# Buffers laid out anew, the first spline tile in halves, another order of instructions, and v of the last image pair convolved by VectorE

**Profiler page.** The page is one execution under the profiler, slowest core; times in us unless marked ns, Lnnn a source line. Parts: engine busy times, 40 slices in busy tenths (PEclk is TensorE's granted clock), DMA queues, the critical chain, the costliest instruction groups (busy, mean ns, idle before and its releaser), DMA issues.

```text
span 404.9 us, 3415 instructions
## 1 busy us (share of the span) xinstructions
PE 379.0 (94%) x1090; PEld 189.0 (47%) x1090; DVE 338.0 (83%) x470; ACT 311.9 (77%) x390; POOL 15.9 (4%) x21
## 2 busy tenths in 40 slices
PE   3899989969976999999999999999999999999996
PEld 2323545348744444554544455545444444443442
DVE  4798999996989693987796897977797989799992
ACT  1387353464897899899797799978889998999940
POOL 9000100100110000000000000000000000000000
PEclk9999999986988999999999999999999999999999
DMA  8800000000000000000000000000000000000000
GB/s 308 354 0 1 2 0 0 1 2 0 0 2 0 2 0 2 0 0 0 2 0 0 1 26 2 1 0 2 0 0 26 0 1 2 0 0 26 1 1 28
DMA packets 3348, 7.98 MB, mean 20 GB/s; under 512 B 384, under 2 KB 2944, under 8 KB 3072
## 3 DMA queue, kind: packets, MB, share of 16 engines
q1 hardware_dynamic: 2752, 7.08, 4.4%
q10 hardware_dynamic: 576, 0.66, 0.6%
HBM read 6.69 MB, written 1.05 MB: 19 GB/s over the span
## 4 chain that ended last, share of the span: by engine, by line
PE 78%; DVE 16%; issue 2%; DMA 1%; ACT 1%; SPq 0%; DVEq 0%
PE ps L1024 31%; PE ps L1043 31%; DVE arena L1306 6%; PE ps L857 4%; PE ps L334 3%; PE ps L985 2%; DMA x<-in_x 1%; PE ps L973 1%; PE ps L318 1%; PE ps L303 1%; DVE arena L1527 1%; PE ps L848 1%; PE ps L958 1%; DVE arena L1373 1%; DVE arena L1302 1%
## 5 line engine op out<-in xcount | busy, mean ns | idle before, releaser
L1024 PE MATMUL ps<-arena,w 128*128 128x512 f32 x288 | 128.9, 599 | 2.7 <-DVE arena L1535 2.7
L1043 PE MATMUL ps<-arena,w 128*128 128x512 f32 x288 | 124.6, 593 | 0.8 <-DVE x L1459 0.8
L1527 DVE TENSOR_TENSOR arena<-arena 128x2048 f32<-128x2048 f32 x40 | 91.1, 2300 | 25.0 <-ACT arena L543 24.9
L543 ACT ACTIVATE arena<-arena,kn 128x2048 f32<-128x2048 f32 x40 | 78.5, 1993 | 11.0 <-DVE arena L1522 9.0
L1043 PEld LDWEIGHTS ps<-arena,w 128*128 128x128 f32 x288 | 54.5, 190 | 69.1 <-issue 64.8
L1024 PEld LDWEIGHTS ps<-arena,w 128*128 128x128 f32 x288 | 54.4, 192 | 65.4 <-issue 65.0
L1535 DVE SCALAR_TENSOR_TENSOR arena<-arena 128x1024 f32<-128x1024 f32 x40 | 47.7, 1221 | 3.3 <-PE ps L1024 2.8
L1547 DVE SCALAR_TENSOR_TENSOR arena<-arena,vecs 128x512 f32<-128x512 f32 x64 | 44.7, 745 | 1.4 <-PE ps L1024 0.8
L1306 DVE SCALAR_TENSOR_TENSOR arena<-arena,vecs 128x528 f32<-128x528 f32 x64 | 45.6, 779 | 0.0
L520 ACT ACTIVATE arena<-arena,neg_knots 128x512 f32<-128x512 f32 x64 | 40.8, 709 | 1.6 <-DVE arena L1522 1.3
L533 ACT ACTIVATE arena<-arena,kn 128x2048 f32<-128x2048 f32 x20 | 40.0, 2000 | 2.0 <-DVE arena L1527 1.6
(11 more groups left out here) (154 smaller groups left out, 334.1 us busy)
## 6 DMA issues: line engine op xcount, KB each, us to landing
w<-in_w SPq DMA_DIRECT2D x2, 2304.0 KB, 13.3
x<-in_x SPq DMA_DIRECT2D x4, 256.0 KB, 5.0
out<-x SPq DMA_DIRECT2D x4, 256.0 KB, 2.2
arena<-in_wa ACTq DMA_DIRECT2D x1, 288.0 KB, 4.1
arena<-in_wb SPq DMA_DIRECT2D x2, 128.0 KB, 5.5
consts<-in_consts ACTq DMA_DIRECT2D x1, 192.0 KB, 3.0
arena<-in_consts ACTq DMA_DIRECT2D x1, 136.0 KB, 5.5
vecs<-in_vecs ACTq DMA_DIRECT2D x1, 28.0 KB, 4.6
```

The lines of the kernel that those rows point to most:

```text
L543: nc.scalar.activation(powers[:, j, :], clamps[:, j, :], ACT.Square, scale=kn[:, 9:10]).then_inc(s_sqr, 1)
L1024: ins = nc.tensor.matmul(ps[:, HIDDEN_BANKS[m % 2], :], w1[:, k, m * P:(m + 1) * P], operand(n, k), start=(i == 0), stop=(i == SLOTS - 1))
L1043: ins = nc.tensor.matmul(ps[:, OUT, :], w2[:, m, k, :], operand(n, k), start=(m == 0 and i == 0), stop=(m == MT - 1 and i == SLOTS - 1))
L1527: nc.vector.tensor_tensor(powers[:, j, :], powers[:, j, :], clamps[:, j, :], ALU.mult).then_inc(s_cube, 1)
```

**Starting point.**

- median of 3 runs (lowest to highest): 407.01 us (406.88 to 408.67)
- the profiled execution: time, span: 406.66 us, 404.9 us
- TensorE matmul busy: 379.0 us (94%)
- VectorE busy: 338.0 us (83%)
- ScalarE busy: 311.9 us (77%)
- mean granted TensorE clock: 0.979

**Task.**

```python
def conv_block(x):                   # on the group-normalised x
    x = conv1x1(x, w0, b0)
    q, k, v = split(depthwise3x3(conv1x1(x, wqkv)))      # 3 * 128 channels
    q, k = q / norm(q), k / norm(k)                      # 8 heads of 16 channels
    dynamic_k = floor(16 * mean(sigmoid(wg2 @ relu(wg1 @ x))))
    attn = where(rank < dynamic_k, q @ k.T * temperature, -inf)
    return softmax(attn) @ v * (a1 + a2 + a3 + a4)
def attn_block(t):                   # 256 tokens an image, on layer-normalised t
    att = softmax((t @ Wq + bq) @ (t @ Wk + bk).T)
    col = att.sum(axis=1)
    y = (col / (1e-9 + col))[..., None] * (t @ Wv + bv) @ Wo + bo
    return relu(batchnorm(y)) + t
def kan_layer(x, w_base, w_spline):  # 8 cubic B-splines on 12 knots
    return silu(x) @ w_base.T + einsum('nig,oig->no', b_splines(x), w_spline)
def ffn(t):                          # 128 -> 512 -> 128
    return kan_layer(kan_layer(t, w1), w2)
x = x + conv_block(gn(x)); t = tokens(x)
t = t + attn_block(ln(t)); t = t + ffn(ln(t))
```

**Modification.**

- The images, the convolved q and k, v and the hidden gate get new places. The padded images of q and k and their sums are kept by halves of the batch, so that the first ring buffer waits for the first two chunks' convolution only, the second for TensorE's taps of v, and the third for all of q and k.
- Tile 0 is computed in two halves (distances, clamps, squares, cubes), and the semaphores of squares and cubes are split by side. VectorE computes the second side's cube ahead of the first in most tiles.
- The nine taps of v of chunk 3 leave TensorE. VectorE computes them in `late_v`, nine instructions spread from tile 1 to tile 4.
- Banks of the matmul results are dealt out anew, and all three engines get another order: `hidden(0, 0)` stands ahead of chunk 1's key sums and of chunk 2's head attention, six taps of chunk 3's q and k stand behind the first operands of tile 0.

```diff
-IMG_LEN = (ACC_ROWS + 3) * ROW
+HALF_LEN = (2 * CHUNK_ROWS + 3) * ROW
+V_LATE = True
+SPLIT = (0,)
+NEAR = tuple(range(20))
...
-        img = take(3, IMG_LEN)
-        acc = take(2, ACC_ROWS, IMG)
-        assert used[0] >= 2 * SLOTS * CH
+        images = [take(2, HALF_LEN)]
+        hid = take(T)
+        assert used[0] <= SLOTS * CH
+        at(SLOTS * CH)
+        images_v = [take(1, HALF_LEN + (CHUNK_ROWS * ROW if V_LATE else 0))]
+        if not V_LATE:
+            images_v.append(take(1, HALF_LEN))
         diag = take(9, P)
         fw = take(FOLD)
         fbias = take(4)
         wg2b = take(P)
         spacing = take(NKNOT - 1)
+        assert used[0] <= 2 * SLOTS * CH
+        at(2 * SLOTS * CH)
+        images.append(take(2, HALF_LEN))
+        acc = [take(2, CHUNK_ROWS, IMG) for u in range(2)]
...
-        v = take(T)
+        v = [take(CHUNK_ROWS * IMG) for c in range(NC - 1 if V_LATE else NC)]
+        v.append(v[0])
...
+                eng.wait_ge(s_taps, 18 * NC // 2)
+                eng.wait_ge(s_sq, B)
+                eng.wait_ge(s_z, NC)
+            elif n == 1:
+                eng.wait_ge(s_vps, len(VCONV))
+            else:
                 eng.wait_ge(s_taps, 18 * NC)
-            else:
-                eng.wait_ge(s_vps, NC)
+                eng.wait_ge(s_sq, 2 * B)
                 eng.wait_ge(s_tps, B)
...
-        VCONV = (5, 6, 7, 5)
-        ATTENTION = ((2, 3, 4), (5, 6, 7), (2, 3, 4), (2, 3, 4))
+        VCONV = (5, 6, 5)
+        ATTENTION = ((2, 3, 4),) * NC
         HIDDEN_BANKS, OUT = (5, 6), 7
+        TRANSPOSED = ((7, 5), (0, 1), (0, 1), (0, 1))
+        SCORES = (7, 0, 0, 0)
...
+            def late_v(begin, end):
+
+                c = NC - 1
+                if begin == 0:
+                    dve.wait_ge(s_proj[3], NC)
+                    dve.wait_ge(s_ops, 1)
+                for j in range(begin, end):
+                    a = tap(2, j, c)
+                    o = v[c][:, 0:(CHUNK_ROWS - 1) * IMG].rearrange("p (r w) -> p r w", w=IMG)
+                    w = vecs[:, V_WDW + 18 + j:V_WDW + 18 + j + 1]
+                    if j == 0:
+                        ins = nc.vector.tensor_scalar(o, a, w, None, ALU.mult)
+                    else:
+
+                        dve.wait_ge(s_vtaps, j)
+                        ins = nc.vector.scalar_tensor_tensor(o, a, w, o, ALU.mult, ALU.add)
+                    ins.then_inc(s_vtaps, 1)
...
-                def far_clamp(n):
+                def far_clamp(n, h=None):
                     if even:
-                        dve.wait_ge(s_dist, n + 1)
+                        dve.wait_ge(s_dist, upto(n, h))
                         if n > 0:
-                            dve.wait_ge(s_cube, 2 * n - 1)
-                        nc.vector.tensor_scalar(clamps[:, 0, :], dist, kn[:, 1:2], 0.0, ALU.subtract, ALU.min).then_inc(s_far, 1)
-
-                def cubes(n, j):
+                            dve.wait_ge(s_cube[0], 2 * n)
+                        nc.vector.tensor_scalar(clamps[:, 0, part(h)], dist[:, part(h)], kn[:, 1:2], 0.0, ALU.subtract, ALU.min)\
+                            .then_inc(s_far, weight(h))
+
+                def cubes(n, j, h=None):
                     if even:
-                        dve.wait_ge(s_sqr, 2 * n + j + 1)
-                        nc.vector.tensor_tensor(powers[:, j, :], powers[:, j, :], clamps[:, j, :], ALU.mult).then_inc(s_cube, 1)
+                        dve.wait_ge(s_sqr[j], upto(n, h))
+                        nc.vector.tensor_tensor(powers[:, j, part(h)], powers[:, j, part(h)], clamps[:, j, part(h)], ALU.mult)\
+                            .then_inc(s_cube[j], weight(h))
 
                 def pairs(n, h):
                     if even:
+                        for j in range(2):
+                            dve.wait_ge(s_cube[j], 2 * n + h + 1 if n in SPLIT else 2 * n + 2)
                         if h == 0:
-                            dve.wait_ge(s_cube, 2 * n + 2)
                             freed(dve, n, 1)
-                        of = slice(h * NQ // 2 * CH, (h + 1) * NQ // 2 * CH)
-                        nc.vector.scalar_tensor_tensor(slots(n, 1 + h * NQ // 2, NQ // 2), powers[:, 1, of], -4.0,
-                                                       powers[:, 0, of], ALU.mult, ALU.subtract).then_inc(s_q, 1)
+                        nc.vector.scalar_tensor_tensor(slots(n, 1 + h * NQ // 2, NQ // 2), powers[:, 1, part(h)],
+                                                       -4.0 if n in NEAR else 4.0, powers[:, 0, part(h)], ALU.mult, ALU.subtract)\
+                            .then_inc(s_q, 1)
...
 
                 pe.wait_ge(s_st, c + 1)
-                pe.wait_ge(s_v, c + 1)
+                if c < len(VCONV):
+                    pe.wait_ge(s_v, c + 1)
+                else:
+                    pe.wait_ge(s_vtaps, 9)
                 for j in range(BC):
                     b = BC * c + j
                     ins = nc.tensor.matmul(ps[:, ATTENTION[c][0], j * N:(j + 1) * N], spread_t[:, c % 2 * BC + j, :],
-                                           v[:, b * N:(b + 1) * N], start=True, stop=True)
+                                           batch_v(b), start=True, stop=True)
...
 # ScalarE, in spline_steps
+                distances(0, 0, 2)
+                centre_distances(0, 0)
+                distances(0, 2, 3)
+                square(0, 1)
+                distances(0, 3, 4)
+                near_clamp(0, 0)
+                deviation(0, 1)
+                centre_distances(0, 1)
+                squares(0, 1, 0)
+                v_out(2)
+                squares(0, 0, 0)
+                qkt_out(2, 0)
+                qkt_out(2, 1)
+                squares(0, 0, 1)
+                near_clamp(0, 1)
+                squares(0, 1, 1)
+                query_out(1)
+                key_out(1)
+                touched(ACT.Exp)
+                exps(1, 0)
+                exps(1, 1)
                 touched(ACT.Silu)
```

More of the change, by code:

```diff
@@ L435, in spline_root, with norms @@
                 nc.scalar.activation(kn[:, 9:10], kn[:, 6:7], ACT.Sqrt).then_inc(s_root, 1)
-            def norms(c):
+            def norms(c, begin, end):
                 act.wait_ge(s_taps, 18 * (c + 1))
[L440 to L443, removed]
+                for i in range(begin, end):
+                    b, t = c * BC + i // 2, i % 2
+                    nc.scalar.activation(junk(t, b), batch_rows(t, b), ACT.Square, accum_out=norm[:, t, b:b + 1]).then_inc(s_sq, 1)
             def norm_sd(c):
@@ L509, in spline_steps, with distances @@
             def spline_steps(even):
-                def distances(n):
+                def distances(n, begin, end):
+                    if even:
+                        if begin == 0:
+                            if n == 0:
+                                act.wait_ge(s_z, NC)
+                            else:
+                                act.wait_ge(s_far, 2 * n)
+                                act.wait_ge(s_near, 2 * n)
+                            source_ready(act, n)
+                        for k in range(begin, end):
+                            nc.scalar.activation(dist[:, k * CH:(k + 1) * CH], source(n), ACT.Abs,
+                                                 bias=neg_knots[:, k + NQ:k + NQ + 1]).then_inc(s_y, 1)
@@ L512, in distances, with squares @@
+                def squares(n, j, h=None):
                     if even:
                         if n == 0:
[L514 to L519, removed]
-                            nc.scalar.activation(dist[:, k * CH:(k + 1) * CH], source(n), ACT.Abs,
-                                                 bias=neg_knots[:, k + NQ:k + NQ + 1]).then_inc(s_y, 1)
@@ L523, in centre_distances @@
[L523 to L533, removed]
@@ L576, in spline_steps @@
+                head_exp(2)
+                relu_out(1)
+                square(1, 1)
                 touched(ACT.Sqrt)
                 deviation(1, 1)
+                norms(3, 0, 3)
+                h_copy(0, 1)
+                norms(3, 3, 4)
+                norm_sd(3)
+                distances(1, 0, 4)
+                centre_distances(1)
+                near_clamp(1)
+                spread_out(2)
+                distances(2, 0, 1)
+                h_copy(0, 2)
+                squares(1, 1)
@@ L660, in spline_steps @@
                 exps(3, 1)
+                near_clamp(8)
+                h_copy(2, 0)
+                distances(9, 0, 2)
+                value_out(3)
+                distances(9, 2, 3)
+                squares(8, 1)
+                distances(9, 3, 4)
+                relu_out(3)
+                squares(8, 0)
                 centre_distances(9)
                 h_copy(2, 1)
+                square(1, 3)
                 near_clamp(9)
+                touched(ACT.Sqrt)
+                deviation(1, 3)
@@ L1098, in _ @@
+            v_taps(1, 8, 9)
+            key_sums(0)
+            key_scales(0)
+            v_taps(2, 0, 3)
```

(225 more changed lines are left out.)

821 lines of the change are left out of this document (380 added, 441 removed).

**Forecast.** VectorE was taken to set the pace ahead of the first spline matmul, TensorE to bound the span from there. 407.0 - 8.2 (v taps) - 7 (gaps and clock) + 1 (waits) = 393 us, range 385.0 to 402.0 us.

**Effect.** Change in run time: -5.0%.

The changed kernel takes 387.49 us (385.76 to 387.9), against 407.56 us before in the same rounds: 20.1 us less, a ratio of 0.950 with a 95% interval of 0.946 to 0.954.

What follows compares the result with a forecast made beforehand.

Steps and rivals of the forecast that it cites:

- What bounds the kernel: VectorE sets the pace ahead of the first spline matmul at 126.57 us; from there TensorE hardly pauses.
- The nine v taps are worth 8.2 us.: Nine taps of v leave TensorE, 8.2 us less there; VectorE gets nine instructions of 779 ns each, 7.0 us.
- The start comes 20 to 30 us sooner.: The spline layer was estimated to start some 20 to 30 us sooner, with attention matmuls filling in behind it.
- What is deferred.: VectorE work put behind the first spline tile: v taps 7.0 us, q and k taps 9.3 us, most later small attention arithmetic.
- Of 19 us of gaps and low clock, 7 us come back.: Ahead of the spline layer TensorE loses 10.7 us in gaps, up to 8.5 us to low clock; 7 us regained.
- The prediction's own 8.5 us for the clock: Granted clocks of 0.96, 0.57, 0.83 and 0.91 in four stretches ahead of the spline layer cost up to 8.5 us.
- One microsecond of new waits behind tile 0.: Charge of 1 us for waits where VectorE's deferred work and tile 1 must fit under TensorE's matmuls.
- The tightness that it feared: Over 20 us of deferred VectorE work plus tile 1 must fit under about 31 us of hidden matmuls and attention matmuls.
- The way to the other side: VectorE late with tiles 1 to 3: TensorE waits some 10 us, clock costs 5 us, early gaps remain; 409 us; slower 0.05.

**Why the prediction was right in its mechanism, and which of its terms were off.**

The change made the kernel 20.1 us faster (407.6 to 387.5 us). The main cause is that the first spline matmul starts 30.6 us earlier, at 95.9 and not at 126.6 us. VectorE's work had set that start: ahead of it VectorE was busy for 110.2 us before and is busy for 83.2 us after. Most of the difference now stands behind the first spline tile, where TensorE is the limit and VectorE has room. Of the 30.6 us, 10.7 us are given back, because attention matmuls that TensorE used to do ahead of the start are now done behind it (278.3 us from the start to the end before, 289.0 us after).

The prediction of 393 us, step by step:

- **What bounds the kernel** (VectorE ahead of the first spline matmul, TensorE behind it). Right on both sides. With eight of the nine v taps simply left out of the kernel before, its time stayed at 406.8 us, and TensorE waited 8.1 us in their place. In the kernel after, eight of VectorE's nine late taps left out gave 387.0 against 387.5 us.
- **The nine v taps are worth 8.2 us.** Wrong as a term of its own, and near in size only because of the other parts. Put back on TensorE in the kernel after they cost 6.2 us (393.7 us). Put back together with the late start (the last six q and k taps ahead of tile 0, tile 0 whole) they cost nothing: 395.9 us, against 395.6 us with the q and k taps ahead alone. They have a worth only once the start is early.
- **The start comes 20 to 30 us sooner.** 30.6 us, just past the upper edge.
- **What is deferred.** With the last six q and k taps of the last pair back ahead of tile 0 the kernel took 395.6 us (+8.1); the prediction had 9.3 us of work there, at 779 ns each, but in a row such taps overlap (fourteen in 9.59 us), so twelve take an estimated 8.2 us. With tile 0 whole it took 391.0 us (+3.5). With both, and v's taps on TensorE ahead of the start, 395.9 us (+8.4). These numbers do not add up: 17.8 us one by one, 8.4 us together. At least for v's taps the trace shows the reason: they lie in the gap of 7.4 us that the q and k taps open.
- **Of 19 us of gaps and low clock, 7 us come back.** This is the term that was too small. TensorE's idle time fell by 6.1 us over the whole span. Its busy time fell by 13.9 us, and nine taps at full clock (18 records in 7.9 us before, so some 7.7 us without the overlap at the end) explain 7.7 of them; the other 6.2 us came without a matmul less. So 12.3 us came back and not 7. Most of the 6.2 us is clock: the mean granted clock of the span was 0.979 before and 0.991 after, which is an estimated 8.5 and 3.5 us of full speed lost (404.9 x 0.021 and 384.9 x 0.009). The remaining 1.2 us are not assigned, and the clock term itself is known to a few us only, since other executions of the kernel before had 0.965 to 0.974 at much the same time. The prediction's own 8.5 us for the clock (its four products add up to 8.6) counts the stretches at full length, idle time included.
- **One microsecond of new waits behind tile 0.** The tightness that it feared is not there: from 96 us to the end TensorE waited 0.3, 0.5 and 0.8 us for VectorE, and the wait of 0.8 us stood in the kernel before as well. With 7.7 + 12.3 us and no such charge the sum is 387 us.

That the forecast of 393 us came within 6 us owes something to luck: it priced the v taps at 8.2 us wherever they stood, and only the early start, which came with them, made them worth nearly that.

The way to the other side (VectorE late with tiles 1 to 3) did not happen, and no run brought it about. Its price of 409 us does not follow from its terms either: 407.0 - 8.2 + 10 + 5 is 413.8 us. Slower kernels came about in another way. With the attention work of the second and third pair moved ahead of tile 0 again, on top of the three parts just named (q and k taps ahead, tile 0 whole, v's taps on TensorE), the kernel took 426.3 us, and 420.3 us with taps spread into the waits: a start at 134.2 and 129.4 us, a mean clock of 0.50 in the last 10 us ahead of it, and a wait of 4.7 us for ScalarE behind it.

What stays open is how the 11.7 us that these three parts do not explain divide. With them undone VectorE has 93.3 us of work ahead of the start, which leaves 16.9 of the 27.0 us to the rest of the new order, but the new banks help to make that order possible: before, the bank of `hidden(0, 0)` was in use by the second pair's attention. Neither the banks nor the fewer table loads on ScalarE (21 and then 16) were tried by themselves.

**What to carry to other kernels.**

In a kernel whose engines execute in program order, find the point from which the bottleneck hardly waits again, and write the time as the start of that point plus the work behind it. Work of the pacing engine that can go behind that point was worth its time here (8.1 us for twelve taps that take some 8.2 us in a row), as long as the bottleneck had nothing else to do in that time. What the bottleneck must then do later comes off (10.7 us in all). Work taken off the bottleneck where it would wait for the pacing engine anyway is worth nothing: eight v taps left out gave 0 us in the kernel before, and nine put back cost 6 us in the kernel after, where no such wait stood. Parts of such a change need not add up, so test each both in the old and in the new surroundings.

**What was not expected of the hardware.**

- A wait can cost TensorE twice. In the run with the attention work ahead the granted clock was 0.50 from 110 to 130 us, where TensorE was busy for 9.7 of 20 us, and in the kernel before with eight taps left out it was 0.74 from 70 to 90 us (0.96 with them in place). So matmuls that saved no time when they were left out had kept the clock up. The low clock can also come behind the wait: in the kernel before TensorE was busy for 2.2 us from 85 to 90 us, and from 90 to 95 us, where it was busy throughout, its clock was 0.50. The Trainium skill, "TensorE: Matmul & The Clock Gate", section "What's actually happening", has the clock at one of two levels, 1.2 and 2.4 GHz, by how busy TensorE was of late; these rows agree, with 0.50 as the lower level and values between as means over both.
- Beyond the nine taps the change took 6.2 us of TensorE's busy time away without taking a matmul away, an estimated 5.0 us of it by the clock. A busy time is not an amount of work until one knows its clock.
